# The recurrent steps from the square on moved one token tile earlier, and two of six final additions moved from VectorE to GpSimd

## The chip, the cores and the metric

The kernel runs on one core of one Trainium2 chip. The core has five engines, each with an instruction queue of its own: TensorE (PE, with its weight loads as PEld), VectorE (DVE), ScalarE (ACT), GpSimd (POOL) and SyncE (SP, which here only issues DMAs). They meet through semaphores. The metric is the device time of one execution in microseconds (us); a kernel's time is the median over its runs.

## The reference

Two layers act on x of shape (4, 256, 256), that is 1024 tokens of width 256. Each layer computes `x = x + s * silu(g)` from the layer norm of x. Layer 0 is not touched by the change. In layer 1, `s` comes from a recurrent layer (with a normalisation over all its values) and `g` from a mixture of eight experts plus one shared expert, of which each token uses one routed expert:

```python
x = L0_attn_hidden_states
xn = _layernorm(x)
x = x + _L0_attn_ref(xn, ...) * _silu(_L0_ffn_ref(xn, ...))
xn = _layernorm(x)
# s: recurrent layer
log_h = a_star + cumlogsumexp(log_values - a_star, axis=1)
log_h = (log_h - log_h.mean()) / std(log_h, ddof=1)      # over all values
h = exp(log_h)[:, 1:, :]
v = h + xn
s = (v - v.mean(-1)) * rsqrt(v.var(-1) + 1e-5) * ln_w + ln_b
# g: experts, one of 8 per token, and the shared one
o = (silu(xs @ w_gate[e]) * (xs @ w_up[e])) @ w_down[e]  # e: the token's expert
g = o + (silu(xn @ sh_gate) * (xn @ sh_up)) @ sh_down
return x + s * _silu(g)
```

## The kernel before, in words

All the arithmetic is in float32, and the program of each engine is written out by hand; the order of the instructions in the code is the order in each engine's queue. Tokens lie on the 128 partitions, in 8 token tiles of 128 (`NT`). Layer 0 comes first, then the layer norm, the first products and the routing of layer 1.

The last part of the program, the one that the change touches, is a loop on every engine over m = 0 to 22 (`M` = 23). An m stands for one group of 128 rows that passes through a feed-forward network. For m = 0 to 4 it is the shared expert on token tiles 0 to 4, for m = 5 to 19 a block of up to 128 tokens that were sorted by expert (15 blocks, k = m - 5, first read from DRAM into `xb`), for m = 20 to 22 the shared expert on token tiles 5 to 7.

In one m PE does, in this order (L1616 to L1631): the gate and up product of m (`gate_up`, L1565, eight matmuls), the two transposes of a later block's rows (`rows_in`, L1583, in m = 4 to 17), the four transposes of the inner rows of m - 1 (`turn_inner`, L1541), the down product of m - 2 (`down`, L1579, eight matmuls), and a `piece`, that is a step of the recurrent layer. In m = 20 two down products stand, one behind the other, and in m = 21 none. `rows_in`, the sums of `piece` and the turning back of the recurrent result share one bank of PSUM, bank 7: `bank7` lets PE wait until the user before has been read. What is read last by DVE is signalled by `s_hback_used`, what is read by ACT by `s_xbT_sb`.

ACT does the Silu of m (L1249), copies of turned rows (L1203, L1197) and its `piece`. DVE multiplies Silu's result with the up product (`inner_rows`, L749), converts the row numbers of a block (`row_numbers`, L773), does an `early_piece` (L852), copies the down product (`out_rows`, L768) and does its `piece`. POOL does its `piece` and stores the blocks' results into `token_rows` in DRAM by an indirect DMA (L1041).

The steps of the recurrent layer are put on values of m by constants: `CUM, SCAN, SUM, MEAN, SQUARE, BACK = 4, 10, 12, 13, 15, 17`. At `MEAN` PE sums over partitions and DVE scales to the mean. ACT squares the deviations at `MEAN + 1` (L1236). At `SQUARE` PE sums (L1604), DVE scales to the variance (L832), POOL takes its root (L902, called at L1031), DVE forms the offset (L834). At `SQUARE + 1` ACT takes the exponent into `hout` (L1241). At `BACK` to `BACK + 3` PE turns `hout` back to tokens on partitions, two tiles in four transposes at a time, into bank 7 (L1612). One m later DVE adds `xn` (`early_piece`, L852) and takes the statistics (L838 to L843), POOL the root. Another m later DVE norms and scales the pair (`normed`, L790 and L794, two operations each).

Behind the loop PE does `turn_inner(22)`, `down(21)` and `down(22)`. SP gathers `token_rows` back into SBUF in four DMAs of two tiles each (L459), once all blocks' stores have landed and `hout` is done. DVE adds the gathered rows to the shared expert's (`with_routed`, L869; for tiles 6 and 7 `last_rows`, L874, straight from PSUM), ACT takes Silu (L1263), and DVE's `result` multiplies with the recurrent layer's result `s1` (L880) and adds x (L881). The order of the results is LAST: tiles 0 and 1, tiles 2 and 3, tile 6, 4, 5, 7. SP stores each as soon as `s_final` has counted it (L463), in that order. DVE's last lines are:

```python
with_routed(0, 2)
with_routed(2, 2)
last_rows(6)
result(0)
with_routed(4, 1)
dve.wait_ge(sem("s_acc"), M - 2)
with_routed(5, 1)
last_rows(7)
for n in range(1, 6):
    result(n)
```

`link` and `tell` are helpers on DVE: they let an instruction count up a semaphore and make DVE wait for it, so that the next one reads what has been written. PE may start `down(22)` once `last_rows(6)` has read the bank.

Of the kernel before, what the change touches and what calls it, by code (L numbers as in the profile page):

```python
# [53 lines left out]
def recurrent_kernel(nc, a, out, debug=None):  # L54
    f32 = mybir.dt.float32
    f32r = mybir.dt.float32r
    ALU = mybir.AluOpType
# [5 lines left out]
    with ctx:  # L63
        def sb(name, shape):
            return ctx.enter_context(nc.sbuf_tensor(name, shape, f32))
# [3 lines left out]
        def sem(name):  # L69
            if name not in sems:  # L70
                sems[name] = ctx.enter_context(nc.semaphore(name))
            return sems[name]
# [13 lines left out]
        x_res = sb("x_res", [P, NT, D])  # L86
        xn = sb("xn", [P, NT, D])
        xnT = sb("xnT", [P, DK, TOK])
        y = sb("y", [P, NT, D])
# [103 lines left out]
        def chain(eng, name):  # L193

            n = [0]

            def link(ins):
                n[0] += 1
                ins.then_inc(sem(name), 1)
                eng.wait_ge(sem(name), n[0])  # L200
                return ins
            return link
# [111 lines left out]
        s1 = seq[3][:, 0:NT * D].rearrange("p (t c) -> p t c", t=NT)  # L314
        routed = seq[2][:, 0:NT * D].rearrange("p (t c) -> p t c", t=NT)
# [28 lines left out]
        A0 = 5  # L344
        M = NT + NBLK
        EARLY = 4
        CUM, SCAN, SUM, MEAN, SQUARE, BACK = 4, 10, 12, 13, 15, 17
        LAST = ((0, 2), (2, 2), (6, 1), (4, 1), (5, 1), (7, 1))
        is_block = lambda m: A0 <= m < A0 + NBLK
        LASTB = A0 + NBLK - 1  # L350
# [10 lines left out]
        def _(sp_):  # L361
            eng = sp_
# [96 lines left out]
                eng.dma_start(routed[:, 2 * h:2 * h + 2, :], t_v[:, 2 * h:2 * h + 2, :]).then_inc(sem(f"s_gathered{h}"), 16)  # L459
            o_v = out.rearrange("(t p) d -> p t d", p=P)  # L460
            for n, (t, w) in enumerate(LAST):
                eng.wait_ge(sem("s_final"), n + 1)
                eng.dma_start(o_v[:, t:t + w, :], routed[:, t:t + w, :]).then_inc(sem("s_out"), 16)  # L463
            eng.wait_ge(sem("s_out"), 16 * len(LAST))

# [12 lines left out]
        def _(dve):  # L478
            link = chain(dve, "s_dve_chain")
# [7 lines left out]
            tt = nc.vector.tensor_tensor  # L487
# [68 lines left out]
            for k in range(2):  # L556
# [3 lines left out]
                v = slice(512 * k, 512 * k + 512)  # L560
# [30 lines left out]
            for g in range(2):  # L591
                for h in range(2):
                    dve.wait_ge(sem("s_QTp"), 2 * g + h + 1)
                    bank, v = ps[:, (4, 7, 2, 3)[2 * g + h], :], slice(h * 512, (h + 1) * 512)
# [79 lines left out]
            for k in range(4):  # L674
                v = slice(2 * k, 2 * k + 2)
# [200 lines left out]
            def result(n):  # L876
                t, tiles = LAST[n]
                v = slice(t, t + tiles)
                dve.wait_ge(sem("s_g1"), n + 1)
                link(tt(y[:, v, :], s1[:, v, :], y[:, v, :], ALU.mult))  # L880
                tt(routed[:, v, :], y[:, v, :], x_res[:, v, :], ALU.add).then_inc(sem("s_final"), 1)  # L881

            with_routed(0, 2)
            with_routed(2, 2)
# [8 lines that stand above are left out]
# [3 lines left out]
        def _(pool):  # L896
            tt = nc.gpsimd.tensor_tensor
# [139 lines left out]
            def rows_out(n):  # L1037
                k = n - A0
                pool.wait_ge(sem("s_row"), k + 1)
                pool.wait_ge(sem("s_acc"), n + 1)  # L1040
                nc.gpsimd.indirect_dma_start(out=token_rows, out_offset=bass.IndirectOffsetOnAxis(row_i[:, k:k + 1], 0),  # L1041
                                             in_=ob[k % OB][:, 0:D], in_offset=None).then_inc(sem(f"s_ob{k % OB}"), 16)

            for m in range(M):
                piece(m)
                for n in downs_in(m):
                    if is_block(n):
                        rows_out(n)


        @block.scalar
        def _(act):
# [112 lines left out]
            def softplus_rows(h):  # L1165
                v = slice(512 * h, 512 * (h + 1))
                A(plain(e1)[:, :, v], plain(kraw)[:, :, v], ACT.Abs).then_inc(sem("s_act1"), 1)
                act.wait_ge(sem("s_act1"), 2 * h + 1)
                A(plain(e1)[:, :, v], plain(e1)[:, :, v], ACT.Exp, scale=-1.0).then_inc(sem("s_act1"), 1)

            def softplus_ln(h):
                v = slice(512 * h, 512 * (h + 1))
                A(plain(e1)[:, :, v], plain(e1)[:, :, v], ACT.Ln, bias=1.0).then_inc(sem("s_l1"), 1)
# [31 lines left out]
            def piece(m):  # L1205
                if m == 0:
                    act.wait_ge(sem("s_k_sb"), 4)
                    softplus_rows(1)
                if m == 1:
                    act.wait_ge(sem("s_act1"), 4)  # L1210
                    softplus_ln(1)
                    act.wait_ge(sem("s_num"), 1)
                    A(hseq, hseq, ACT.Ln, bias=1.0).then_inc(sem("s_l3"), 1)
                if m == 2:
                    act.wait_ge(sem("s_softplus"), 1)
                    A(e1, hmin, ACT.Exp).then_inc(sem("s_act1"), 1)
                if m == 3:
                    act.wait_ge(sem("s_act1"), 5)
                    A(e1, e1, ACT.Ln, bias=1.0).then_inc(sem("s_e2"), 1)
                if CUM <= m < CUM + 4:  # L1220
                    k = m - CUM
                    act.wait_ge(sem("s_acum0"), 1)
                    act.wait_ge(sem("s_acum"), k + 1)
                    A(steps4(e1)[:, k // 2, 2 * (k % 2):2 * (k % 2) + 2, 1:T1], ps[:, B7, :].rearrange("p (b t) -> p b t", b=2),
                      ACT.Copy).then_inc(sem("s_acum_sb"), 1)
                if m == SCAN - 1:
                    act.wait_ge(sem("s_scan_in"), 1)
                    A(hseq, hseq, ACT.Exp)
                    act.wait_ge(sem("s_dmax"), 2)
                    A(kpos, kpos, ACT.Exp).then_inc(sem("s_scan_exp"), 1)  # L1230
                if m == SCAN + 1:
                    act.wait_ge(sem("s_scan"), 1)
                    A(kraw, kraw, ACT.Ln).then_inc(sem("s_scan_ln"), 1)
                if m == MEAN + 1:
                    act.wait_ge(sem("s_mean"), 1)
                    A(hseq, kraw, ACT.Square, bias=small[:, 11, 0:1], accum_out=small[:, 12, 0:1]).then_inc(sem("s_sumsqh"), 1)  # L1236
                if m == SQUARE + 1:
                    act.wait_ge(sem("s_hscale"), 1)
                    act.wait_ge(sem("s_sumsqh"), 1)
                    for f in range(DK):  # L1240
                        last = A(hout[:, f * TOK:(f + 1) * TOK].rearrange("p (b t) -> p b t", b=NB), steps4(kraw)[:, f, :, 1:T1],  # L1241
                                 ACT.Exp, scale=small[:, 14, 0:1], bias=small[:, 15, 0:1])
                    last.then_inc(sem("s_hout"), 1)

            for m in range(M):
                act.wait_ge(sem("s_gu"), m + 1)
                if m >= 2:
                    act.wait_ge(sem("s_h"), m - 1)
                A(act_sb[m % 2], ps[:, BG[m % 2], :], ACT.Silu).then_inc(sem("s_silu"), 1)  # L1249
                for k in blocks_in(m):  # L1250
                    rows_in(k)
                if m > EARLY:
                    inner_turned(m - 1)
                piece(m)
# [425 lines left out]
```

## Time and profile before

| what | us |
|---|---|
| median of three runs | 514.59 (512.63 to 515.12) |
| the profiled execution, its own time | 511.14 |
| its span, first to last instruction | 509.1 |
| PE busy with matmuls | 454.5 (89%) |
| DVE busy | 314.2 (62%) |
| ACT busy | 261.2 (51%) |
| POOL busy | 196.6 (39%) |
| mean granted clock of TensorE | 0.976 of 2.4 GHz |

The busy times are sums over the whole span and overlap. The chain of work that ended last, followed back from the last instruction, is PE for 55% of the span, DVE for 15%, ACT for 8%. From 380 us on, the granted clock is full until PE has no work left.

A line of a timeline gives start, duration, engine, line of the code, operation, output and inputs, the number of merged instructions, and in brackets how long the engine had been idle and what released it. PE's spans are modelled where matmuls overlap, so eight matmuls may show 3.60 us while the next begins 3.43 us after their start.

### The profile page before, as it was taken

The page shows a single profiled execution, that of the slowest core. Times are in us where ns is not written, and L with a number is a line of the kernel's source. Part 1 is how long each engine was busy: PE and PEld are TensorE (multiplying, and loading weights), DVE is VectorE, ACT ScalarE, POOL GpSimd, SP SyncE. Part 2 cuts the span into 40 slices and gives each one's busy share as a digit, 9 for nine tenths or more (in the row PEclk, how much of TensorE's full clock was granted, in tenths as well). Part 3 has the DMA queues.
Part 4 walks back from the last instruction along what each step waited for, and adds up shares of the span by engine and source line. Part 5 has one row for each costly group of instructions (what it writes and reads, how often), then busy time and mean ns, then how long its engine had stood idle before and what let it go on. Part 6 is the DMA issues. An engine that isn't in the chain of part 4 may idle for free.

```text
span 509.1 us, 8325 instructions
## 1 busy us (share of the span) xinstructions
PE 454.5 (89%) x2408; PEld 302.7 (59%) x2408; DVE 314.2 (62%) x1084; ACT 261.2 (51%) x669; POOL 196.6 (39%) x275
## 2 busy tenths in 40 slices
PE   1999868699879999998999989998979999999993
PEld 1675426376546676676766658864545566666562
DVE  5039584955847767877998963546553465422567
ACT  1454204455637676776887861117892247345112
POOL 1035903455848776754111000103831165221220
PEclk9999997789999999998999999999999999999998
DMA  8990108078860111001000009768211101110023
GB/s 287 192 250 1 43 0 196 3 114 119 114 109 18 26 43 42 2 2 42 3 2 0 1 3 345 274 218 297 73 32 31 32 30 44 52 43 21 23 79 107
DMA packets 35752, 42.15 MB, mean 83 GB/s; under 512 B 10144, under 2 KB 29728, under 8 KB 35200
## 3 DMA queue, kind: packets, MB, share of 16 engines
q1 hardware_dynamic: 34608, 38.64, 29.2%
q0 software_dynamic: 1104, 3.02, 1.7%
q8 instruction: 19, 0.31, 0.3%
q14 instruction: 21, 0.17, 0.1%
HBM read 27.22 MB, written 6.04 MB: 65 GB/s over the span
## 4 chain that ended last, share of the span: by engine, by line
PE 55%; DVE 15%; SPq 10%; ACT 8%; issue 7%; DMA 2%; POOL 1%; DVEq 1%; ACTq 0%; POOLq 0%
PE ps L1565 13%; PE ps L1579 7%; SPq L412 6%; PE ps L1494 5%; PE ps L1269 4%; SPq L401 4%; PE ps L233 3%; PE ps L226 3%; PE ps L1331 3%; PE ps L1477 3%; PE ps L1376 3%; PE ps L225 2%; DVE EXP L255 2%; PE ps L1286 2%; DVE R L246 2%
## 5 line engine op out<-in xcount | busy, mean ns | idle before, releaser
L269 POOL TENSOR_SCALAR MB<-MB,ri 128x128 f32<-128x128 f32 (+1 forms) x128 | 69.9, 559 | 53.9 <-DVE ri L261 53.4
L279 ACT ACTIVATE MB<-MB,mx 128x128 f32<-128x128 f32 (+1 forms) x128 | 57.1, 447 | 57.2 <-DVE mx L246 57.1
L246 DVE CUSTOM_DVE_ANT_0 MB<-ps,tables 128x128 f32<-128x128 f32 (+1 forms) x128 | 40.4, 353 | 29.5 <-PE ps L226 29.2
L1565 PE MATMUL ps<-EXP,rope_feat 128*128 x120 | 54.2, 594 | 0.2 <-issue 0.2
L279 ACT ACTIVATE R<-R,mx 128x128 f32<-128x128 f32 (+1 forms) x128 | 48.8, 446 | 9.8 <-DVE mx L246 9.6
L749 DVE TENSOR_TENSOR MB<-MB,ps 128x512 f32<-128x512 f32 x23 | 15.8, 687 | 56.6 <-ACT MB L1249 29.6
L1249 ACT ACTIVATE MB<-ps 128x512 f32<-128x512 f32 x23 | 13.7, 597 | 61.4 <-PE ps L1565 61.3
L255 DVE COPY EXP<-ps 128x384 f32<-128x384 f32 x80 | 43.7, 548 | 2.0 <-PE ps L233 2.0
L246 DVE CUSTOM_DVE_ANT_0 R<-ps,tables 128x128 f32<-128x128 f32 (+1 forms) x128 | 39.2, 353 | 4.4 <-PE ps L226 3.1
L1331 PE MATMUL ps<-EXP,y 128*128 128x512 f32 x64 | 35.7, 642 | 6.6 <-DVE q_tail L562 3.0
L902 POOL TENSOR_TENSOR rstd<-ve,half_neg 128x2 f32<-128x2 f32 (+1 forms) x9 | 7.8, 869 | 79.4 <-DVE ve L685 52.4
L233 PE MATMUL ps<-ident,R 128*128 128x128 f32 x192 | 33.4, 285 | 4.1 <-DVE EXP L255 2.9
L1565 PEld LDWEIGHTS ps<-EXP,rope_feat 128*128 128x128 f32 x120 | 22.5, 190 | 24.3 <-issue 23.9
L233 PE MATMUL ps<-ident,MB 128*128 128x128 f32 x192 | 32.0, 277 | 3.0 <-POOL MB L269 2.3
L1041 POOL DMA_INDIRECT token_rows<-MB,row_i x15 | 16.6, 1109 | 40.4 <-DVE MB L768 39.0
L233 PEld LDWEIGHTS ps<-ident,MB 128*128 128x128 f32 x192 | 24.8, 143 | 11.2 <-POOL MB L269 5.3
L1565 PE MATMUL ps<-SH,xnT 128*128 128x512 f32 x64 | 28.7, 594 | 0.8 <-ACT R L1181 0.8
L1579 PE MATMUL ps<-EXP,MB 128*128 x120 | 28.5, 380 | 0.9 <-DVE MB L768 0.9
L1494 PE MATMUL ps<-SH,EXP 128*128 128x256 f32 x128 | 28.1, 379 | 0.0
L921 POOL TENSOR_TENSOR R<-R,rope_feat 128x512 f32<-128x512 f32 x16 | 22.8, 1432 | 13.5 <-DMA R<-R 13.5
L1058 ACT ACTIVATE xnT<-ps 128x256 f32<-128x256 f32 x16 | 5.7, 383 | 43.1 <-PE ps L1269 42.9
L969 POOL CAST QS<-EXP 128x256 fp32r (+1 forms) x32 | 11.8, 403 | 40.0 <-PE ps L226 38.0
(258 smaller groups left out, 1053.9 us busy)
## 6 DMA issues: line engine op xcount, KB each, us to landing
EXP<-in_w_gu SPq DMA_DIRECT2D x8, 1024.0 KB, 11.3
R<-R SPq DMA_DIRECT2D x64, 64.0 KB, 2.0
EXP<-in_w_dn SPq DMA_DIRECT2D x8, 512.0 KB, 12.0
EXP<-in_w_nope SPq DMA_DIRECT2D x1, 2048.0 KB, 11.4
EXP<-in_w_o SPq DMA_DIRECT2D x1, 2048.0 KB, 14.2
EXP<-xn SPq DMA_DIRECT2D x16, 128.0 KB, 4.6
EXP<-EXP SPq DMA_DIRECT2D x16, 128.0 KB, 4.8
MB<-sorted_rows SPq DMA_DIRECT2D x15, 128.5 KB, 2.0
```

Of the source, the lines that this page charges most:

```text
L233: last = nc.tensor.transpose(ps[:, TB[l % 2], k * P:(k + 1) * P], c.prob[l % c.prob_depth][:, k * P:(k + 1) * P], ident[:, :])
L246: last = nc.vector.tensor_tensor_reduce(out=c.scr[l % c.scr_depth][:, lo:hi], in0=ps[:, c.banks[l % c.depth], lo:hi], in1=mask[:, lo:hi], ...
L255: nc.vector.tensor_copy(c.turned(l), ps[:, TB[l % 2], 0:WIDE]).then_inc(c.s_pt, 1)
L269: last = nc.gpsimd.tensor_scalar(v[:, lo:hi], v[:, lo:hi], ri[:, at, k + q:k + q + 1], 1.0, ALU.mult, ALU.mult)
L279: last = nc.scalar.activation(c.prob[l % c.prob_depth][:, lo:hi], c.scr[l % c.scr_depth][:, lo:hi], ACT.Exp, bias=c.least(l, q), scale=-1. ...
L401: eng.dma_start(rot[32 * k:32 * k + 32, v], raw[32 * (k ^ 1):32 * (k ^ 1) + 32, v]).then_inc(sem(f"s_swapped{h}"), 16)
L412: eng.dma_start(QT[j // 2][at:at + HD, 2 * a_:2 * a_ + 2, :], part[src:src + HD, :, :]).then_inc(sem("s_spread"), 16)
L921: tt(v, v, rope_feat[:, 0, :].unsqueeze(1).broadcast_to([P, 2, S]), ALU.mult).then_inc(sem("s_cosine"), 1)
L1331: mm_(ps[:, QB[h], :], wcat0[:, n, at:at + P], qaT0[:, h * 512:(h + 1) * 512], start=True, stop=False)
L1494: last = mm_(ps[:, 6 + k % 2, q * D:(q + 1) * D], xcT[:, n, t * P:(t + 1) * P], wo_abs[:, n, :], start=(n == 0), stop=(n == NP - 1))
L1565: last = mm_(ps[:, bank, :], rows(k), weight(m, k * 2 * FF + w * FF, FF), start=(k == 0), stop=(k == 1))
L1579: last = mm_(ps[:, BD, 0:D], innT_sb[m % 2][:, k * P:(k + 1) * P], weight(m, DK * 2 * FF + k * D, D), start=(k == 0), stop=(k == 3))
```

## The change

It does two things.

First, SQUARE becomes 14 (15 before) and BACK 16 (17 before). MEAN stays 13, and ACT's square now stands in m = MEAN itself. So on all engines the square, its sum, the variance and its root, the exponent, the turning back, the statistics and the norm stand one m earlier.

Second, for the first two results (tiles 0 and 1, tiles 2 and 3) DVE does only the multiplication and signals `s_weighted`. The addition of x, one operation of 128x512 each, stands at the end of POOL's program, behind its whole loop, and signals `s_final_pairs`. SP waits for that signal ahead of the first two stores. The other four results stay on DVE and count `s_final` from 1.

```diff
-        CUM, SCAN, SUM, MEAN, SQUARE, BACK = 4, 10, 12, 13, 15, 17
+        CUM, SCAN, SUM, MEAN, SQUARE, BACK = 4, 10, 12, 13, 14, 16
...
             for n, (t, w) in enumerate(LAST):
-                eng.wait_ge(sem("s_final"), n + 1)
+                if n < 2:
+                    eng.wait_ge(sem("s_final_pairs"), n + 1)
+                else:
+                    eng.wait_ge(sem("s_final"), n - 1)
...
                 dve.wait_ge(sem("s_g1"), n + 1)
-                link(tt(y[:, v, :], s1[:, v, :], y[:, v, :], ALU.mult))
-                tt(routed[:, v, :], y[:, v, :], x_res[:, v, :], ALU.add).then_inc(sem("s_final"), 1)
+                if n < 2:
+                    tt(y[:, v, :], s1[:, v, :], y[:, v, :], ALU.mult).then_inc(sem("s_weighted"), 1)
+                else:
+                    link(tt(y[:, v, :], s1[:, v, :], y[:, v, :], ALU.mult))
+                    tt(routed[:, v, :], y[:, v, :], x_res[:, v, :], ALU.add).then_inc(sem("s_final"), 1)
...
+            for n in range(2):
+                v = slice(LAST[n][0], LAST[n][0] + 2)
+                pool.wait_ge(sem("s_weighted"), n + 1)
+                tt(routed[:, v, :], y[:, v, :], x_res[:, v, :], ALU.add).then_inc(sem("s_final_pairs"), 1)
...
-                if m == MEAN + 1:
+                if m == MEAN:
                     act.wait_ge(sem("s_mean"), 1)
                     A(hseq, kraw, ACT.Square, bias=small[:, 11, 0:1], accum_out=small[:, 12, 0:1]).then_inc(sem("s_sumsqh"), 1)
```

## Rows read from the trace of the kernel before

**Rows 1.** The span and the mean granted clock of the core.

```profile
core 0: 509.1 us, clock 0.976
```

**Rows 2.** The chain that ended last, by time: start us, us, what.

```profile
458.29 3.43 PE ps L1565 x8
...
464.11 0.44 PE ps L1269 x4
...
496.12 0.88 DVE R L790 x2
...
499.39 0.43 DVE y L874
...
502.02 0.42 DVE y L874
502.44 0.61 DVE y L880
...
503.07 0.69 DVE R L881
...
506.52 0.42 DVE R L881
```

**Rows 3.** Timeline of PE: start us, us, what, idle before and its releaser.

```profile
380.74 0.41 PE L1269 MATMUL ps<-ident,MB 128*128 128x128 f32 x2 [2.79 <-ACT rope_feat L1203]
...
464.38 3.60 PE L1565 MATMUL ps<-EXP,rope_feat 128*128 x8
...
470.08 0.63 PE L1269 MATMUL ps<-ident,R 128*128 128x128 f32 x4
...
496.35 1.97 PE L1579 MATMUL ps<-SH,MB 128*128 128x256 f32 x8 [0.17 <-DVE y L768]
```

**Rows 4.** Timeline of ACT, tiles 14 and 18.

```profile
445.32 2.02 ACT L1236 ACTIVATE R<-R,small 128x2056 f32<-128x2056 f32 x1
...
468.02 0.60 ACT L1249 ACTIVATE MB<-ps 128x512 f32<-128x512 f32 x1 [4.35 <-PE ps L1565]
```

**Rows 5.** Timeline of DVE, tiles 17 and 18.

```profile
463.54 0.15 DVE L773 CAST row_i<-MB 128x1 int32<-128x1 f32 x1
...
468.65 0.69 DVE L749 TENSOR_TENSOR MB<-MB,ps 128x512 f32<-128x512 f32 x1 [4.08 <-ACT MB L1249]
469.25 0.68 DVE L852 TENSOR_TENSOR R<-ps,xn 128x512 f32<-128x512 f32 x1
```

**Rows 6.** Busy time in a window: us, PE, PEld, DVE, ACT, POOL, clock, DMA share, GB/s.

```profile
379.00:380.00 1.00, 0.00 (x0) 0.00 (x0) 1.00 (x1) 0.99 (x2) 0.00 (x0) 1.00 0.00 0
```

**Rows 7.** Line 459, the gather: issue ns min/median/max, first and last start, and landing.

```profile
L459 SPq DMA_DIRECT2D R<-token_rows x4: 371/462/470, 492.5 to 493.9; - x4
...
DMA to landing us min/median/max: 3.0/3.7/4.3
```

**Rows 8.** Line 921 on POOL: ns min/median/max.

```profile
L921 POOL TENSOR_TENSOR R<-R,rope_feat x16: 1265/1274/1776, 61.5 to 206.0; 128x512 f32<-128x512 f32 x16
```

**Rows 9.** Timeline of POOL, additions and roots.

```profile
408.63 1.89 POOL L1025 TENSOR_TENSOR R<-R 128x1024 f32<-128x1024 f32 x1
...
415.47 4.00 POOL L1025 TENSOR_TENSOR R<-R 128x1024 f32<-128x1024 f32 x1 [1.70 <-DVE R L782]
...
420.64 4.56 POOL L1028 TENSOR_TENSOR R<-R 128x2056 f32<-128x2056 f32 x1
...
471.90 0.73 POOL L902 TENSOR_TENSOR rstd<-ve,half_neg 128x2 f32<-128x2 f32 x1 [5.61 <-DVE ve L843]
...
478.57 0.88 POOL L902 TENSOR_TENSOR rstd<-ve,half_neg 128x2 f32<-128x2 f32 x1 [4.71 <-DVE ve L843]
```

**Rows 10.** Timeline of DVE beside the second and the last of those.

```profile
415.41 2.30 DVE L816 TENSOR_TENSOR R<-R 128x2056 f32<-128x2056 f32 x1
...
478.39 0.88 DVE L790 SCALAR_TENSOR_TENSOR R<-R,mv,tables 128x256 f32<-128x256 f32 x2
```

**Rows 11.** Line 821 on DVE, the scan: ns min/median/max.

```profile
L821 DVE TENSOR_TENSOR_SCAN R<-R x8: 661/668/1344, 424.4 to 429.2; 128x257 f32<-128x257 f32 x8
```

## The prediction

> **What bounds the kernel now.** I read the span first [rows 1], then the chain of waits in order of time [rows 2], then the timelines of the engines around the moved steps, then the lines that show GpSimd (POOL) and VectorE (DVE) at work together. Up to the last tiles the chain is TensorE (PE) alone: each tile's gate and up product is on it with 3.43 us and each pair of tiles turned back (L1612) with 0.44 us [rows 2]. In the end the reader is to see the chain pass to DVE: the last layer norm (L790, L794) from 496.12, the addition for tile 6 at 499.39, the one for tile 7 at 502.02, then five results until 506.94 [rows 2], and 2.16 us of stores up to the span's end. The change acts at both places, so a wait that it puts on PE is paid in full, and what it takes from DVE's end comes back in full unless something else ends last.
>
> The profiled execution took 511.14 us, 2.0 us outside the span of 509.1 [rows 1]; the median of the runs is 514.59, 3.45 us above it. I work out a difference in the profiled execution and add it to the median.
>
> **Square, variance, exponent one tile sooner: 0.** Square takes 2.02 us on ScalarE (ACT), which waits 4.35 us for PE before the Silu of a tile [rows 4]; Square moves from one such gap into another of the same shape. The mean is there as late in its tile as the square was asked for, and the root on POOL, ahead of an indirect store in its queue, keeps that place one tile sooner. Without the cover, Silu would be up to 2 us late, and PE needs it only after the whole next product.
>
> **Turning back from tile 16: a new wait on PE.** The four turns use bank 7, which the token blocks' transposes (`rows_in`) use too. Before, the last block is turned at tile 17 ahead of the first turn; the turns at tiles 18 to 20 wait for DVE at a tile's end. Now the first turn comes at tile 16, and `rows_in(14)` at tile 17, right behind the gate and up product, must wait until DVE has read bank 7 (`s_hback_used`), which DVE does only after that tile's Silu and product. Behind it PE queues everything else.
>
> Its size, from the start G of a product: at tile 18 G is 464.38 [rows 3] and Silu starts at 468.02 [rows 4], G + 3.64. DVE's product starts 0.63 later and hands over 0.60 after that [rows 5]; at tile 17 the row numbers come between, 0.15 long [rows 5], of which by the overlap seen in the product (0.69 long, 0.60 apart) 0.06 counts. The read L852 takes 0.68 [rows 5] and PE starts 0.15 after its end (469.93 to 470.08, [rows 3]). Sum: G + 5.76. Without a wait PE goes on at G + 3.43 [rows 2]. **Stall: 2.33 us.** Bounds: 2.0 if the reads overlap more, 2.8 by the one wait of this same kind in the trace, the second `rows_in` at 380.74, which waited 2.79 us for bank 7 [rows 3]. I take 2.33, from the rows of this very pattern. The other engines gain slack by it, PE none.
>
> All four turns now lie ahead of tile 20's last down product, where three did: **+0.44** there [rows 2], given back behind it. So everything from tile 20 on stands 2.77 us later, measured at that down product; the store of the last blocks and the gather of the routed rows (L459) move with it.
>
> **The end of DVE: about 1.2 back.** The layer norm's last 1.8 us (496.12 to 497.94) now run one tile sooner, under tile 22's product. What is late next? Tile 6's addition needs PE's down product, started at 496.35 and 1.97 long [rows 3], so at 498.4, less 0.44 now; and the gather's fourth part, issued at 493.9 and landing up to 4.3 us later [rows 7], at 498.2. Against 499.39 that is **-1.19**; if the fourth part lands at the median 3.7, PE sets it and -1.4; if it is late, -1.0.
>
> **The additions on POOL.** The last pair's addition, 0.69 [rows 2] and a gap, leaves DVE: **-0.72**. On POOL one such addition takes 1.27 us alone: the 128x512 rows of L921 [rows 8]. I use these, with half of L1025's 1.89 for 128x1024 (0.95, [rows 9]) and the longest L921 row, 1.78, as ends.
>
> It isn't alone: behind both multiplications DVE goes on with two-input operations from SBUF. The trace shows what then happens. L1025 took 1.89 us by itself and 4.00 when DVE's L816 (2.30) had started just before it [rows 9, 10]: POOL waited. The other way round, the first L821 scan took 1.34 against 0.67 for the others [rows 11] while POOL's L1028 ran to 425.20 [rows 9]: DVE waited. POOL also gets in between DVE operations without a gap: the root is 0.73 by itself and 0.88 when it starts in DVE's pair of L790 (478.39 to 479.27, [rows 9, 10]), late by the rest of the first only.
>
> So at the end POOL waits for one DVE operation, then holds DVE for some 1.14 us (1.27 less the 0.13 that had passed before it was stopped: 4.00 - 1.89 = 2.11 lost to an operation that had 2.24 to go). For the last pair that is **+1.13** on the four results behind it. For the first pair, multiplied right after tile 6's addition (L): multiplication to L + 1.02, `with_routed(4)` to L + 1.37, POOL to L + 2.51, `with_routed(5)` to L + 2.95, tile 7 at L + 2.97, where PE alone lets it start at L + 2.63 (499.39 to 502.02): **+0.34**. Ends for the two together: 0 (nothing held) to 2.5 (1.78 in place of 1.27).
>
> The Trainium skill speaks against this part: SBUF — State Buffer, Who interferes with whom, says that a VectorE instruction with two SBUF inputs and a GpSimd instruction that reads SBUF exclude each other, and that the first to issue keeps the port to its end. The rows just named agree. With the rule the sum is the one below; without it, it would be 0.86.
>
> The stores wait in SP's queue in the order pair, pair, 6, 4, 5, 7: the last pair's signal now comes from POOL at about 2.2 us after its multiplication started, before tile 6 is done, so the last store isn't held.
>
> **Sum:** 0.44 + 2.33 - 1.19 - 0.72 + 0.34 + 1.13 = **+2.33 us**, 514.59 + 2.3 = **516.9 us**, 0.45% slower. About 0.5% (2.6 us) is what a measurement of this kernel can tell from no change, so this is the upper part of "same".
>
> **Rivals.** *POOL comes too late (slower).* If DVE's short gaps don't let POOL in, its last addition starts only when DVE's series is over, 3.86 us after the pair's multiplication started, and ends at 5.0; five stores queued behind it go out some 0.4 us apart (the length of an issue, [rows 7]), so the last is issued near 6.7, not 4.6, and ends about 2.3 us later than before. With 0.44 + 2.33 - 1.19 = 1.58 that is +3.9: 518.5. It decides once the addition ends later than 3.9 us. Against it stands the root that was let in [rows 9]; for it, that the root is only 128x2.
>
> *POOL and DVE don't meet.* If the two additions cost DVE nothing, +0.86: 515.4. Against it speak [rows 9 to 11]; for it, that the additions might run in short gaps.
>
> *No wait for bank 7.* If something had PE past the bank in time, only the end counts: 0.44 - 1.19 - 0.72 = -1.47 with no contention, 513.1, what the change is for. I see no order of the code that allows it: DVE's read stands behind that tile's Silu.
>
> *The clock falls.* A lower granted clock after the stall would lengthen the tiles after it. PE's wait of 2.79 us left it at 1.00, the 2.4 GHz level, in a window in which PE did nothing [rows 3, 6]; I count it among the rest.
>
> **Chances.** Forecast 0.50, POOL too late 0.15, no meeting 0.20, no wait 0.08, the rest 0.07. Around +2.3 with a stall of 2.0 to 2.8, the port's 0.95 to 1.78 and a scatter like that of the three runs, four in ten of the forecast's cases lie over 2.6 us (0.21); with POOL too late (0.13) and some of the rest, slower has 0.38. Faster needs -2.6, which not even the sum without wait and port gives: 0.05 for scatter. Same 0.57. The range goes from the no-meeting case less about 1 us of scatter, 514.3, to the late POOL with some scatter, 519.1; the case without a wait and the rest's extremes fall out.
>
> **What would show it.** On PE's timeline a wait of 2.3 us ahead of `rows_in` at tile 17, released by DVE L852, and none where the turns stand; the chain with DVE L852 in it. At the end the layer norm beside tile 22's product, tile 6's addition some 1.6 us later than before. On POOL two additions of over 1.3 us, and within each one DVE operation of 1.3 to 1.6 us where 0.42 is normal. The prediction is wrong if PE's wait is under 1.5 or over 3 us, if DVE's last operations keep their 0.42, or if the store of the second pair is issued behind DVE's last result.

## The result, and the profile after

| | before | changed |
|---|---|---|
| median, 18 runs each, us | 514.57 | 516.88 |
| ratio to before, 95% interval | | 1.0052 (1.0028 to 1.0076) |
| the profiled execution's span, us | 509.1 | 517.3 |
| mean granted clock in it | 0.976 | 0.971 |

The median is the predicted 516.9. The ratio says 2.7 us slower, with 1.4 to 3.9 us as the ends of the interval.

The two profiled spans differ by 8.2 us, and that isn't the change's size: the product of tile 16, ahead of which nothing on PE waits for the change, starts at 456.54 us in the changed kernel and at 452.23 in the one before, and at 451.04 in a second profile of the changed one. Before tile 16 the executions differ by several us whatever the kernel. So I compare a stretch: from the start of tile 16's product to the end of DVE's last operation. It is 54.71 us before and 58.60 in the changed kernel, **3.89 us more**. The start of the stretch and, as a mark inside it, tile 20's second down product, in the kernel before and then in the changed one:

```profile
452.23 3.68 PE L1565 MATMUL ps<-EXP,rope_feat 128*128 x8
...
483.84 1.99 PE L1579 MATMUL ps<-EXP,MB 128*128 x8 [0.86 <-DVE MB L768]
```

```profile
456.54 3.60 PE L1575 MATMUL ps<-EXP,rope_feat 128*128 x8
...
492.55 1.99 PE L1589 MATMUL ps<-EXP,MB 128*128 x8 [0.77 <-DVE MB L771]
```

The timeline of PE in the changed kernel, tiles 17 and 18 (start us, us; L1575 is the gate and up product, L1279 transposes, L1589 the down product):

```profile
462.80 3.60 PE L1575 MATMUL ps<-EXP,rope_feat 128*128 x8
468.56 0.85 PE L1279 MATMUL ps<-ident,MB 128*128 128x128 f32 x6 [2.16 <-DVE R L855]
469.24 2.93 PE L1589 MATMUL ps<-EXP,MB 128*128 x8
471.96 1.06 PE L1279 MATMUL ps<-ident,R 128*128 128x128 f32 x4
472.82 3.87 PE L1575 MATMUL ps<-EXP,rope_feat 128*128 x8
```

From the product's start to the transposes it is 5.76 us, with the new wait's releaser named as DVE's read L855 (L852 before). But then the down product shows 2.93 us where 1.89 is usual, and the turns 1.06 for 0.60. The windows of the same stretch say why (columns as in [rows 6]; the last but two is the granted clock):

```profile
469.00:470.00 1.00, 1.00 (x8) 0.92 (x7) 0.00 (x0) 0.94 (x2) 0.00 (x0) 0.97 0.00 0
470.00:471.00 1.00, 1.00 (x4) 0.83 (x3) 0.00 (x0) 0.04 (x1) 0.00 (x0) 0.50 0.00 0
472.00:473.00 1.00, 1.00 (x6) 1.00 (x5) 0.74 (x3) 0.00 (x0) 0.00 (x0) 0.50 0.00 0
473.00:474.00 1.00, 1.00 (x4) 0.39 (x3) 0.77 (x5) 0.00 (x0) 0.08 (x1) 0.82 0.00 0
```

Behind the wait the clock fell to 0.50, the 1.2 GHz level, while PE was busy. From tile 17's product to tile 18's it is 10.02 us, where wait and work at full clock make 8.59 (5.76, then 0.66, 1.73 and 0.44); tile 18's product loses another 0.28 (3.71 to the transposes, not 3.43). The fall costs 1.71 us.

The end on DVE (L872 is `with_routed`, L877 `last_rows`, L887 the addition of x) and POOL's two additions, L1058:

```profile
507.13 0.42 DVE L877 TENSOR_TENSOR y<-ps,R 128x256 f32<-128x256 f32 x1 [1.34 <-DMA R<-token_rows]
507.48 0.68 DVE L884 TENSOR_TENSOR y<-R,y 128x512 f32<-128x512 f32 x1
508.07 1.85 DVE L872 TENSOR_TENSOR y<-y,R 128x256 f32<-128x256 f32 x2
509.96 0.42 DVE L877 TENSOR_TENSOR y<-ps,R 128x256 f32<-128x256 f32 x1
...
511.35 1.40 DVE L887 TENSOR_TENSOR R<-y,x_res 128x256 f32<-128x256 f32 x1
...
513.13 0.43 DVE L887 TENSOR_TENSOR R<-y,x_res 128x256 f32<-128x256 f32 x1
...
514.72 0.42 DVE L887 TENSOR_TENSOR R<-y,x_res 128x256 f32<-128x256 f32 x1
```

```profile
508.24 1.40 POOL L1058 TENSOR_TENSOR R<-y,x_res 128x512 f32<-128x512 f32 x1 [8.62 <-DVE y L884]
511.06 1.41 POOL L1058 TENSOR_TENSOR R<-y,x_res 128x512 f32<-128x512 f32 x1 [1.42 <-DVE y L884]
```

The layer norm is gone from here. DVE's idle time ahead of tile 6's addition is now put down to the gather. While POOL adds, one operation of DVE stretches: the pair of L872 takes 1.85 for 0.88, the first L887 1.40 for 0.42. The other three keep their 0.42.

In numbers, by the mark:

| part of the stretch | before | changed | difference | predicted |
|---|---|---|---|---|
| tile 16's product to the mark | 31.61 | 36.01 | +4.40 | +2.77 |
| the mark to tile 6's addition | 15.55 | 14.58 | -0.97 | -1.19 |
| tile 6's addition to tile 7's | 2.63 | 2.83 | +0.20 | +0.34 |
| tile 7's addition to DVE's end | 4.92 | 5.18 | +0.26 | +0.41 |
| sum | 54.71 | 58.60 | +3.89 | +2.33 |

### The profile page after: what moved, and what is told of

It reads as the page before. It is cut to its first block, busy times and chain, and to the rows that moved or that the text cites. A ratio compares the mean times of both kernels' runs of the same rounds, so it can differ in the third digit from the quotient of the medians.

```text
span 517.3 us, 8324 instructions
## 1 busy us (share of the span) xinstructions
PE 458.5 (89%) x2408; PEld 303.6 (59%) x2408; DVE 311.9 (60%) x1082; ACT 261.5 (51%) x669; POOL 197.8 (38%) x277
## 4 chain that ended last, share of the span: by engine, by line
PE 50%; DVE 14%; issue 11%; ACT 9%; SPq 6%; DMA 4%; POOL 3%; DVEq 1%; ACTq 0%; POOLq 0%
PE ps L1575 9%; PE ps L1504 5%; PE ps L1589 4%; PE ps L1341 4%; PE ps L226 3%; PE ps L233 3%; PE ps L1386 3%; SPq L412 3%; PE ps L1279 3%; ACT R L279 3%; PE ps L1487 3%; SPq L401 3%; PE ps L225 3%; PE ps L1296 2%; DVE EXP L255 2%
## 5 line engine op out<-in xcount | busy, mean ns | idle before, releaser
L269 POOL TENSOR_SCALAR MB<-MB,ri 128x128 f32<-128x128 f32 (+1 forms) x128 | 67.4, 539 | 57.4 <-DVE ri L261 56.9
L1575 PE MATMUL ps<-EXP,rope_feat 128*128 x120 | 54.7, 598 | 0.3 <-issue 0.3
L1575 PEld LDWEIGHTS ps<-EXP,rope_feat 128*128 128x128 f32 x120 | 23.0, 195 | 25.0 <-issue 24.7
L1589 PE MATMUL ps<-EXP,MB 128*128 x120 | 29.5, 390 | 0.8 <-DVE MB L771 0.8
L1575 PE MATMUL ps<-SH,xnT 128*128 128x512 f32 x64 | 28.7, 594 | 0.8 <-ACT R L1191 0.8
```

The costliest lines, as they stand in the source:

```text
L269: last = nc.gpsimd.tensor_scalar(v[:, lo:hi], v[:, lo:hi], ri[:, at, k + q:k + q + 1], 1.0, ALU.mult, ALU.mult)
L1575: last = mm_(ps[:, bank, :], rows(k), weight(m, k * 2 * FF + w * FF, FF), start=(k == 0), stop=(k == 1))
L1589: last = mm_(ps[:, BD, 0:D], innT_sb[m % 2][:, k * P:(k + 1) * P], weight(m, DK * 2 * FF + k * D, D), start=(k == 0), stop=(k == 3))
```

## The experiments

Three theories were set against each other at first. A: the wait for bank 7, with the fall of the clock behind it, is the main cost, the port the smaller one. B: the port is the whole cost. C: neither matters, and the time ahead of tile 16 is the difference. Ratios are to runs of the kernel before on the same chip; "stretch" is the one defined above, less the 54.71 of before.

### The schedule alone

```diff
-        CUM, SCAN, SUM, MEAN, SQUARE, BACK = 4, 10, 12, 13, 15, 17
+        CUM, SCAN, SUM, MEAN, SQUARE, BACK = 4, 10, 12, 13, 14, 16
...
-                if m == MEAN + 1:
+                if m == MEAN:
```

> Only the first half: the steps from the square on one tile sooner, all six additions on DVE as before. Theory A (the new wait for bank 7 is the main cost): PE waits 2.2 us ahead of rows_in at tile 17, and where the granted clock falls behind that wait as it did in the profile of the changed kernel, another 1.7 us; with the 0.44 of the fourth turn and 1.0 back at DVE's end this is 1.7 to 3.4 us slower than before, 0.3 to 0.7%. Rival B (the port that DVE and POOL share is the main cost, the schedule is harmless): 1 us faster than before. Rival C (neither matters, the 4.3 us ahead of tile 16 in the two profiles are the cost): the same as before within scatter, and no difference from the run with the additions alone.

Measured: 1.0088 (1.0058 to 1.0119), stretch +3.24. The schedule alone carries the loss, and B falls. So does C, since this run and the next differ. The timeline of PE:

```profile
464.22 1.37 PE L1269 MATMUL ps<-ident,MB 128*128 128x128 f32 x6 [2.16 <-DVE R L852]
465.38 3.09 PE L1579 MATMUL ps<-EXP,MB 128*128 x8
```

The same wait of 2.16, and slow work behind it.

### The additions on POOL alone

The rest of the change's diff, with SQUARE and BACK as before.

> Only the second half: the two pairs' additions on POOL, the schedule as before. Theory A: tile 5's addition of the routed rows and the first addition of x behind the second pair's product each take 1.4 us in place of 0.42, POOL's additions 1.4 us each; with 0.72 saved and most of the first one hidden this is 0.3 to 0.5 us slower than before, 0.1%, which the times can't tell from none. Rival B: it carries the whole of the change's loss, 2.3 us or more. No wait for bank 7 on PE and no fall of the clock between tiles 14 and 22.

Measured: 0.9986 (0.9961 to 1.0012), stretch +0.41, as A has it. The timeline of DVE has the same two stretched operations:

```profile
502.81 1.84 DVE L872 TENSOR_TENSOR y<-y,R 128x256 f32<-128x256 f32 x2
...
506.08 1.37 DVE L887 TENSOR_TENSOR R<-y,x_res 128x256 f32<-128x256 f32 x1
```

### POOL's additions made small

```diff
-                tt(routed[:, v, :], y[:, v, :], x_res[:, v, :], ALU.add).then_inc(sem("s_final_pairs"), 1)
+                tt(routed[:, v, 0:1], y[:, v, 0:1], x_res[:, v, 0:1], ALU.add).then_inc(sem("s_final_pairs"), 1)
```

> The changed kernel with POOL adding one column in 256 of the two pairs; the rest of x is left out of tiles 0 to 3 of the output. Theory A (POOL holds DVE while it reads): tile 5's addition and the first addition behind the second pair's product take 0.42 us again, not 1.4, tile 7's addition starts 0.2 us sooner behind tile 6's and the end comes 1.0 us sooner behind tile 7's: 1.2 us in all. Rival E (those two DVE operations are long for another reason, a stalled semaphore or Silu's data): they stay at 1.4.

One profiled execution. DVE's operations, and below them POOL's first addition:

```profile
503.09 0.88 DVE L872 TENSOR_TENSOR y<-y,R 128x256 f32<-128x256 f32 x2
...
506.17 0.43 DVE L887 TENSOR_TENSOR R<-y,x_res 128x256 f32<-128x256 f32 x1
```

```profile
503.25 0.30 POOL L1058 TENSOR_TENSOR R<-y,x_res 128x2 f32<-128x2 f32 x1 [8.26 <-DVE y L884]
```

With the same semaphores and a short addition both are back at 0.42 to 0.44 for each operation: it is POOL's reading that held DVE, and E falls. Tile 6's to tile 7's addition is 2.63 again (0.20 less), tile 7's to DVE's end 4.20 (0.98 less): 1.18 of the 1.2 expected.

### The wait for bank 7 taken away

DVE reads the turned pair at the end of the tile that turned it, when it is idle:

```diff
-                if BACK < m <= BACK + 4:
-                    k = m - BACK - 1
+                if BACK <= m < BACK + 4:
+                    k = m - BACK
                     dve.wait_ge(sem("s_hback"), k + 1)
...
-                early_piece(m)
                 for n in downs_in(m):
                     out_rows(n)
                 piece(m)
+                early_piece(m)
```

> The whole change, but DVE reads each turned pair from bank 7 at the end of the tile in which PE turns it, not behind the next tile's product. Theory A: the wait ahead of rows_in at tile 17 is gone (2.2 us), with it the fall of the clock there (1.7 us) and the small waits at tiles 18 and 19 (0.1 each and 0.24); left are 0.44 of the fourth turn, 0.5 of the port, 1.0 back: 0 to 0.5 us faster than before, about 2.5 to 4 us faster than the changed kernel. Rival B: as slow as the changed kernel, 2.3 us over before, though the wait is gone.

Measured: 0.9996 (0.9966 to 1.0027), stretch -1.02. PE at tile 17:

```profile
463.27 3.60 PE L1575 MATMUL ps<-EXP,rope_feat 128*128 x8
466.71 0.82 PE L1279 MATMUL ps<-ident,MB 128*128 128x128 f32 x6
```

3.44 us, no wait, and the products of tiles 17 and 18 are 6.26 us apart, not 10.02. Against the changed kernel the stretch is 4.9 us shorter, more than expected: 3.76 between these two products, 0.28 of the slow product behind them, and 0.83 at tiles 18 and 19, whose small waits weigh twice what I had summed.

> The first half alone with DVE's reads at the end of the tile: no wait for bank 7, no addition on POOL. Theory A: 0.44 - 1.0 - 0.4 = about 1 us faster than before, 0.2%, the end of DVE ruled by the gather of the routed rows. Rival B: 1 us faster as well, and e1 equal to it. Rival C: the same as before.

Measured: 0.9977 (0.9947 to 1.0008), stretch -1.57. That is 0.55 less than with the additions on POOL. Of it 0.42 lies behind tile 6's addition, the price of the port as in the 0.41 above; the rest lies ahead of it, where the gather lands.

### Is it the wait that lowers the clock?

PE does something unused while it would wait, into the bank that tile 18's gate product overwrites:

```diff
+                if m == BACK + 1:
+                    pe.wait_ge(sem("s_silu"), m)
+                    pe.wait_ge(sem("s_h"), m)
+                    for k in range(5):
+                        mm_(ps[:, BG[(m + 1) % 2], :], ident[:, :], xnT[:, 0, 0:512], start=True, stop=True)
```

> The changed kernel with five matmuls of 128x128x512 on PE ahead of rows_in at tile 17, into the bank of the next tile's gate product, whose contents are not used: 2.15 us of work in the 2.16 us in which PE waited. The output is untouched. Theory A (the granted clock falls because PE waits there): the clock stays at 1.00 behind tile 17, and from the start of tile 17's product to that of tile 18's it is 8.6 us as predicted, not 10.0 as in the two profiles with the wait; the kernel is 1.4 to 1.7 us faster than the changed one, 0.3 to 0.5% over before rather than 0.5 to 0.9. Rival D (the fall has nothing to do with the wait, it comes at this time in any case): the clock falls as before and 10 us stay.

Measured: 1.0089 (1.0054 to 1.0125), stretch +4.18, so not faster. The filling was mis-sized: the trace shows ten passes for the five float32 matmuls.

```profile
468.90 4.45 PE L1635 MATMUL ps<-xnT,ident 128*128 128x512 f32 x10
473.19 0.82 PE L1279 MATMUL ps<-ident,MB 128*128 128x128 f32 x6
```

They held PE for 4.29 us, 2 us longer than the wait. The work behind them ran at its usual pace (0.82, not 0.85 to 1.52), which already speaks for A, but the time is no test. With half the width:

```diff
-                        mm_(ps[:, BG[(m + 1) % 2], :], ident[:, :], xnT[:, 0, 0:512], start=True, stop=True)
+                        mm_(ps[:, BG[(m + 1) % 2], 0:256], ident[:, :], xnT[:, 0, 0:256], start=True, stop=True)
```

> As the filled wait, but each of the five matmuls only half as wide, 128x256: ten passes of 0.216 us as those of the down product have, 2.16 us in all, where the wider ones had 4.29. Theory A (the clock falls because PE does nothing there): the clock stays at 1.00 behind tile 17, from tile 17's product to tile 18's it is 8.5 to 8.6 us, not the 10.0 to 10.3 of the four profiles with the wait, and from tile 16's product to the end of DVE's last operation 56.9, not 58.6. Rival D (the fall comes from something else in the changed schedule): 10 us and a fallen clock.

PE's timeline, and the clock from 468 to 472 us:

```profile
464.40 3.60 PE L1575 MATMUL ps<-EXP,rope_feat 128*128 x8
467.83 2.32 PE L1635 MATMUL ps<-xnT,ident 128*128 128x256 f32 x10
470.16 0.85 PE L1279 MATMUL ps<-ident,MB 128*128 128x128 f32 x6
470.84 1.89 PE L1589 MATMUL ps<-EXP,MB 128*128 x8
472.57 0.60 PE L1279 MATMUL ps<-ident,R 128*128 128x128 f32 x4
473.01 3.60 PE L1575 MATMUL ps<-EXP,rope_feat 128*128 x8
```

```profile
468.00:472.00 4.00, 4.00 (x22) 3.29 (x22) 1.35 (x3) 1.58 (x3) 0.00 (x0) 1.00 0.00 0
```

The transposes still start 5.76 us behind the product's start, DVE still sets that, but the clock stays at 1.00 and 8.61 us lie between the products. The stretch is +2.06, 1.8 less than the changed kernel's. D falls. In time it is 1.0060 (1.0027 to 1.0093), and the changed kernel beside it:

> The changed kernel again, timed beside the one with the short filling on the same chip. With the clock falling behind every wait, it is 3.9 us slower than before (0.76%) and 1.7 us slower than the filled one; if the fall comes in only a part of the executions, between 2.2 and 3.9 (0.43 to 0.76%).

1.0092 (1.0057 to 1.0127), stretch +3.85. The two medians are 518.09 and 519.87, 1.8 us apart as the stretches are, though the intervals overlap. PE behind the wait:

```profile
470.03 1.51 PE L1279 MATMUL ps<-ident,MB 128*128 128x128 f32 x6 [2.16 <-DVE R L855]
471.34 2.94 PE L1589 MATMUL ps<-EXP,MB 128*128 x8
```

Once more the changed kernel, in one profiled execution:

> The changed kernel once more, for a second look at its trace. If the fall of the clock belongs to the wait, it is there again behind tile 17, and 10.0 us lie between the products of tiles 17 and 18; if it came by chance, 8.6 us. From the start of tile 16's product to the end of DVE's last operation 58.6 us as in the first profile in the one case, 56.9 in the other.

```profile
457.30 3.60 PE L1575 MATMUL ps<-EXP,rope_feat 128*128 x8
463.06 1.21 PE L1279 MATMUL ps<-ident,MB 128*128 128x128 f32 x6 [2.16 <-DVE R L855]
...
467.58 3.60 PE L1575 MATMUL ps<-EXP,rope_feat 128*128 x8
```

10.28 us between the products, stretch +3.84. In all five profiles with this wait (three of the changed kernel, the schedule alone, the small additions) the clock fell behind it; in none of the eight without it did it fall between tiles 14 and 22.

### The reads at the tile's end, and the gather's last part first

The schedule with DVE's reads at the tile's end, and the gather's part for tiles 6 and 7 first:

```diff
-            for h in range(4):
+            for h in (3, 0, 1, 2):
                 eng.dma_start(routed[:, 2 * h:2 * h + 2, :], t_v[:, 2 * h:2 * h + 2, :]).then_inc(sem(f"s_gathered{h}"), 16)
```

> The first half with DVE's reads at the end of the tile, and of the gather's four parts the one for tiles 6 and 7 issued first. Theory A (tile 6's addition waits for the part that is issued last): the wait for the gather ahead of it, 1.3 us, shrinks, and the addition starts when PE's product is done, 0.3 to 0.45 us sooner, counted from tile 20's second down product; 1.8 to 2.0 us faster than before from tile 16 on. Rival F (the four parts share the transfer, the order doesn't matter): no change beyond 0.1 us.

Measured: 0.9948 (0.9912 to 0.9985), stretch -1.77. Tile 6's addition (L874 here) comes 14.32 us after the mark, 0.20 sooner than in the run without the new order: less than expected, since DVE now waits for the parts of the first pairs. Nor is the 0.20 shown to be the order's doing: in the nine profiles with the earlier schedule and the old order the addition comes 14.22 to 14.66 us after the mark. Whether the order matters (rival F) stays open.

```profile
498.28 0.69 DVE L869 TENSOR_TENSOR y<-y,R 128x512 f32<-128x512 f32 x1 [0.63 <-DMA R<-token_rows]
499.32 0.69 DVE L869 TENSOR_TENSOR y<-y,R 128x512 f32<-128x512 f32 x1 [0.34 <-DMA R<-token_rows]
500.05 0.42 DVE L874 TENSOR_TENSOR y<-ps,R 128x256 f32<-128x256 f32 x1
```

> The first half with DVE's reads at the end of the tile and the gather's last part issued first, timed once more beside the others: by its stretch from tile 16 on 1.8 us (0.35%) faster than before; if its first ratio of 0.9948 was its own and not scatter, 2.7 us.

Measured: 0.9978 (0.9955 to 1.0001), stretch -1.69. The stretch agrees with the first; by it, the first ratio is scatter on the good side. 1.7 us, 0.33%, lies in both intervals, and 1.57 of it were there without the new order. Both ratios lie below those of the changed kernel; that this version is faster than the kernel before is shown by its stretches and by the first interval, while the second just reaches no change.

## Why the prediction was right, and where its sum was not

The number and the sign were right: slower, in the upper part of what can hardly be told from no change. Step by step:

- **The square one tile sooner costs nothing: held.** ACT squares at 445.35 for 2.01 us and is idle for 0.86 ahead of tile 14's Silu; tiles 14 and 15 take their usual 6 us on PE.

```profile
445.35 2.01 ACT L1246 ACTIVATE R<-R,small 128x2056 f32<-128x2056 f32 x1 [1.72 <-DVE small L833]
...
448.32 0.60 ACT L1259 ACTIVATE MB<-ps 128x512 f32<-128x512 f32 x1 [0.86 <-PE ps L1575]
```

- **The wait for bank 7: held to the digit.** From the start G of tile 17's product PE goes on at G + 5.76, released by DVE's read, in all five profiles; that is 2.33 us over G + 3.43. Of the +4.40 up to the mark 1.71 is the fall of the clock, and the other 2.69 stand against the predicted 2.77.
- **The clock: this step failed.** The prediction put a fall behind the wait among the rest, with 0.07 for all of it, because one wait of 2.79 us had left the clock at 1.00 [rows 3, 6]. That was one execution. The same wait at tile 4, 2.58 to 2.79 us long, stands in all thirteen profiles, and in eight of them the clock fell at it, in that of the changed kernel too:

```profile
383.29 0.41 PE L1279 MATMUL ps<-ident,MB 128*128 128x128 f32 x2 [2.79 <-ACT rope_feat L1213]
```

```profile
386.00:387.00 1.00, 1.00 (x3) 0.48 (x2) 0.87 (x2) 0.00 (x0) 0.00 (x0) 0.50 0.71 208
```

  At tile 17 it fell in all five, for 1.7 us. With this term the sum would have been about 4.0, over the prediction's own mark of 2.6 for "slower". The filled wait, where the clock can't be blamed, measures +2.06 against the predicted 2.33.
- **DVE's end:** -0.97 for -1.19; the gather does set it, with its longest landing at 4.4 us, 0.1 over the longest of before, while PE's 0.44 had been counted right.
- **The port:** the mechanism held (one DVE operation per addition, POOL let in behind the operation that runs); +0.20 and +0.98 for +0.34 and +1.13. The additions themselves took 1.40 us, not 1.27; the 0.13 more may be the wait for the DVE operation that ran, which no run separates. The rule of the Trainium skill that the prediction cites (SBUF — State Buffer, Who interferes with whom) agrees with the experiment with small additions: with POOL's addition at 0.30 us, no DVE operation beside it was stretched.
- **The rivals:** POOL wasn't too late (its last addition ended at 512.47, DVE at 515.14), and the two did meet. The price given for a late POOL was a little high: a last store at 6.7 in place of 4.6 is 2.1 us later, not 2.3.

By the trace the change costs 3.9 us in each of three profiles of the changed kernel. The first set of runs says 2.7 (1.4 to 3.9), the second 4.7 (2.9 to 6.5); 3.9 lies in both, at the upper end of the first. So the predicted median was met to the digit by luck: the sum left out 1.7 us, the misses at DVE's end and at the port (+0.22 and -0.29) nearly cancelled each other, and the first set's interval holds 2.3 and 3.9 alike. Whether the clock falls in every execution isn't shown, since only profiled ones show where it falls. The mean granted clocks of the timed runs point to a fall in most of them. A fall like this one lowers the mean by 1.71 / 517 = 0.003. The runs of the schedule alone have 0.970, those of the kernel before on the same chip 0.974. The second set of the changed kernel has 0.968, the kernel before and the short filling on the same chip 0.970. With six runs in each case, and single runs that scatter by more than 0.003, this is a sign and no proof.

## What to carry to other kernels

Moving a step earlier moves its users of shared buffers past each other: list for each bank who waits for whom in the new order, and count from the start of the instruction ahead of the wait. A wait on PE is priced by its length and by the work behind it at the lower clock; look for such waits in several profiles before calling them harmless. Two additions moved from DVE to POOL were not free where DVE's operations beside them read two operands from SBUF: they cost 0.41 to 0.46 us in sum, where a saving of 0.72 was the aim. Beside operations of another kind nothing was tried.

## What was not expected of the hardware

A wait of PE of 2.16 us was followed by the 1.2 GHz level in five profiles of five, and with one of 2.58 to 2.79 us at another place the clock fell in eight of thirteen. The length alone doesn't decide there: of the six waits of 2.79 us two, that of the kernel before and one of the changed kernel, left the clock at 1.00. In the five the fall came, by their windows, between 0.0 and 1.4 us after PE had work again (470.04 behind 470.03 in the changed kernel's second timing, 469.94 behind 468.56 in its first profile), and cost 1.6 to 1.7 us each time. What decides at the second place stays open. Filling the wait with work that nobody uses kept the clock and won back 1.8 us.
